# Decoder kernel: gate product in two column groups with a sum on VectorE, pair mask in four row groups, head outputs turned into the score banks, addition of bo at a later place on GpSimd

**Trace summary.** The page is one execution under the profiler, slowest core; times in us unless marked ns, Lnnn a source line. Parts: engine busy times, 40 slices in busy tenths (PEclk is TensorE's granted clock), DMA queues, the critical chain, the costliest instruction groups (busy, mean ns, idle before and its releaser), DMA issues.

```text
span 1797.6 us, 67819 instructions
## 1 busy us (share of the span) xinstructions
PE 1604.6 (89%) x27618; PEld 1283.2 (71%) x27618; DVE 1351.9 (75%) x3323; ACT 860.0 (48%) x2449; POOL 918.3 (51%) x1234
## 2 busy tenths in 40 slices
PE   0788999899999999999999999999999999999974
PEld 0566777677777777777777777777777777777752
DVE  4456787777887778787878878787878788787875
ACT  2144454454554455455545544554555455445542
POOL 1033554555564565456455545654564565456553
PEclk9899999999999999999999999999999999999995
DMA  4022222222222221222222222222222222222110
GB/s 147 30 78 73 67 76 93 72 70 94 70 78 86 81 83 71 93 70 83 81 94 70 77 87 73 90 71 94 70 81 83 91 73 77 87 71 89 68 66 30
DMA packets 53829, 141.14 MB, mean 79 GB/s; under 512 B 8767, under 2 KB 10431, under 8 KB 45578
## 3 DMA queue, kind: packets, MB, share of 16 engines
q1 hardware_dynamic: 53770, 140.31, 23.1%
HBM read 122.98 MB, written 17.30 MB: 78 GB/s over the span
## 4 chain that ended last, share of the span: by engine, by line
PE 48%; ACT 17%; POOL 15%; issue 11%; DVE 8%; SPq 1%; DMA 0%; POOLq 0%; ACTq 0%; DVEq 0%
ACT Dx L640 11%; POOL Dx L752 6%; PE bank L351 5%; PE quad L421 5%; PE bank L359 4%; PE bank L360 4%; PE bank L362 4%; PE quad L408 4%; POOL xr L743 4%; PE bank L478 4%; PE bank L502 3%; PE bank L488 3%; PE bank L447 3%; PE bank L449 3%; DVE x L942 3%
## 5 line engine op out<-in xcount | busy, mean ns | idle before, releaser
L747 POOL TENSOR_TENSOR ex<-ex,w_rec 128x512 f32<-128x512 f32 x64 | 67.1, 1048 | 677.2 <-DVE w_rec L906 677.2
L640 ACT ACTIVATE Dx<-Mb,a_col 128x128 f32<-128x128 f32 x1024 | 311.8, 392 | 3.5 <-DMA Mb<-m_rows 3.5
L767 POOL TENSOR_TENSOR h_rs<-h_ve,half_neg 128x16 f32<-128x16 f32 x64 | 187.7, 2933 | 57.9 <-DVE h_ve L979 57.9
L610 ACT ACTIVATE x1T<-bank 128x512 f32<-128x512 f32 x64 | 38.3, 598 | 335.1 <-PE bank L351 335.1
L752 POOL TENSOR_SCALAR_AFFINE_SELECT Dx<-Dx 128x512 f32<-128x512 f32 x256 | 159.3, 634 | 2.2 <-ACT Dx L640 2.2
L961 DVE SCALAR_TENSOR_TENSOR Dx<-quad,Dx 128x512 f32<-128x512 f32 x256 | 156.5, 666 | 3.9 <-PE quad L466 3.3
L781 POOL TENSOR_TENSOR rs<-ve,half_neg 128x1 f32<-128x1 f32 x192 | 104.5, 544 | 51.2 <-DVE ve L927 51.2
L942 DVE TENSOR_SCALAR x<-r,mv,rs 128x512 f32<-128x512 f32 x64 | 53.7, 838 | 98.5 <-POOL rs L781 98.5
L359 PE MATMUL bank<-wq_high,x_high 128*128 128x512 f32 x256 | 116.9, 457 | 0.0
L359 PE MATMUL bank<-wv_high,x_high 128*128 128x512 f32 x256 | 113.1, 442 | 1.0 <-issue 0.9
L359 PE MATMUL bank<-wk_high,x_high 128*128 128x512 f32 x256 | 113.3, 443 | 0.0
(11 more groups left out here) (163 smaller groups left out, 4546.9 us busy)
## 6 DMA issues: line engine op xcount, KB each, us to landing
Mb<-m_rows SPq DMA_DIRECT2D x64, 1024.0 KB, 4.6
xb<-in_x SPq DMA_DIRECT2D x256, 64.0 KB
xr<-in_x SPq DMA_DIRECT2D x64, 256.0 KB, 4.1
cb<-in_ctx SPq DMA_DIRECT2D x64, 256.0 KB, 2.6
out_dram<-yo SPq DMA_DIRECT2D x64, 256.0 KB, 4.0
Dx<-in_wq SPq DMA_DIRECT2D x4, 256.0 KB, 4.7
Dx<-in_wk SPq DMA_DIRECT2D x4, 256.0 KB, 5.5
Mb<-in_wv SPq DMA_DIRECT2D x4, 256.0 KB, 5.9
```

Source lines behind the costliest of these rows:

```text
L640: last = go(Dx[t.parity()][:, j, n, :], Mb[t.parity()][:, h, :], ACT.Exp, bias=a_col[t.parity()][:, h:h + 1], scale=-1.0)
L767: tt(h_rs[:], h_ve[:], half_neg[:], ALU.pow).then_inc(s.hrs_sb, 1)
```

**Timings so far.**

- median of 3 runs: 1801.04 us (1797.04 to 1804.22)
- profiled execution: 1799.05 us, span 1797.6 us
- TensorE matmuls, busy: 1604.6 us, 89%
- VectorE busy: 1351.9 us, 75%
- ScalarE busy: 860.0 us, 48%
- GpSimd busy: 918.3 us, 51%
- chain that ended last, by engine: PE 48%, ACT 17%, POOL 15%, issue 11%, DVE 8%
- one step in the steady part (start of the x1 transposes, 879.81 to 905.85 us in the chain): 26.04 us
- granted TensorE clock, 200 to 1700 us: 0.99 to 1.00 of full

**Task.**

```
# x, ctx: (64, 128, 512); 16 heads of 32
q, k, v = x @ Wq.T + bq, x @ Wk.T + bk, x @ Wv.T + bv     # then rope on q, k
att = softmax(q k / sqrt(32))          # over the 16 heads of one token: 'bshd,bstd->bsht'
x = layernorm(x + att v @ Wo.T + bo)

# gated cross attention, queries x, keys and values ctx
ig = concat(x, ctx, ctx) @ Wi + bi     # 16 input gates a token
fg = concat(x, ctx, ctx) @ Wf + bf     # 16 forget gates a token
F  = cumsum(log_sigmoid(fg));  log_D = F_s - F_t + ig_t  (t <= s);  D = exp(log_D - rowmax)
C  = (x_h ctx_h / sqrt(32)) * D;  h = C ctx_h / max(|sum C|, exp(-rowmax))
x  = layernorm(x + headnorm(h) * ln_scale)

# feed-forward: the best of 8 experts by a gate, a rank-8 update, then layernorm
```

**Patch.**

- Gate product: the parts of x1 and of ctx become two products of 48 rows each, in the column groups from 0 and from 64, issued in turn. The means of ctx move to rows 16 to 31. ScalarE copies the first with the bias, VectorE adds the second to it (`m_gsum`), and the softplus waits for that sum.
- Pair mask: each of the four 32-row groups has its own copy of the mask's factors, and the four products of one step use one row group each.
- H goes to columns 128 to 259 of the four score banks, copied out by one ScalarE instruction; it waits for the end of the score subtraction of `b` in place of LT. The transpose of the gate sums waits for the copy of HT in place of that of H.
- GpSimd: the addition of bo (`p_xres`) moves from the head of the step to behind the fourth mask; the addition of x1 to r2 (`r_r2`) moves ahead of the first two masks.
- Before the loop: 27 warming products in place of 26, and other memsets.

```diff
             def a_S(t):
...
                 for w in range(4):
-                    mm(quad[:, w, 0:P], pair_l[:], pair_r[:], start=True, stop=True, skip_group_check=True)
+                    rows = slice(32 * w, 32 * w + 32)
+                    mm(quad[:, w, 0:P], pair_l[rows, :], pair_r[rows, :], start=True, stop=True, skip_group_check=True)
...
                 for n in range(CH):
-                    mm(bank[7][0:GM, 0:P], wg_sb[:, 0, n, :], x1T[t.parity()][:, n, :], start=(n == 0), stop=False)
-                for n in range(CH):
-                    last = mm(bank[7][0:GM, 0:P], wg_ctx[:, n, :], cT[t.parity()][:, n, :], start=False,
-                              stop=(n == CH - 1))
+                    mm(bank[7][0:GW, 0:P], wg_sb[:, 0, n, :], x1T[t.parity()][:, n, :], start=(n == 0),
+                       stop=(n == CH - 1), skip_group_check=True, tile_position=(0, 0))
+                    last = mm(bank[7][64:64 + GW, 0:P], wg_ctx[:, n, :], cT[t.parity()][:, n, :], start=(n == 0),
+                              stop=(n == CH - 1), skip_group_check=True, tile_position=(0, 64))
...
             def m_aT(t):
...
-                pe.wait_ge(s.Hs_sb, upto(t, 1))
+                pe.wait_ge(s.HT_sb, upto(t, 1))
...
             def m_HT(t):
...
-                pe.wait_ge(s.gs_sb, upto(t, -1))
+                pe.wait_ge(s.gsum_sb, upto(t, -1))
...
             def m_H(t):
                 pe.wait_ge(s.HT_sb, upto(t))
-                pe.wait_ge(s.LT_sb, upto(t, 3))
+                pe.wait_ge(s.sub_sb, upto(t, -2))
                 for n in range(CH):
-                    last = mm(bank[6 + n // 2][:, (n % 2) * TW:(n % 2 + 1) * TW], HT[:, n, :], head_t[:],
-                              start=True, stop=True)
+                    last = mm(quad[:, n, P:P + TW], HT[:, n, :], head_t[:], start=True, stop=True, skip_group_check=True)
...
             def x_Y(t):
-                pe.wait_ge(s.Hs_sb, upto(t, -3))
+                pe.wait_ge(s.LT_sb, upto(t))
...
             def m_softplus(t):
-                act.wait_ge(s.gs_sb, upto(t))
+                act.wait_ge(s.gsum_sb, upto(t))
...
             def m_Hs(t):
...
-                for m in range(2):
-                    last = go(Hs[:, 2 * m:2 * m + 2, :], bank[6 + m][:, 0:2 * TW].rearrange("p (c n) -> p c n", n=TW),
-                              ACT.Copy)
-                last.then_inc(s.Hs_sb, 1)
+                go(Hs[:], quad[:, :, P:P + TW], ACT.Copy).then_inc(s.Hs_sb, 1)
...
             # gpsimd
             def step(a):
-                if a.real():
-                    p_xres(a)
+                if d.real():
+                    r_r2(d)
                 if c.real():
                     m_mask(c, 0)
                     m_mask(c, 1)
-                if d.real():
-                    r_r2(d)
                 if b.real():
                     rsqrt(b, ve1, rs1, s.ve1_sb, s.rs1_sb, s.x1_sb)
                 if c.real():
                     m_mask(c, 3)
                 if a.real():
+                    p_xres(a)
                     a_scale(a)
...
+            def m_gsum(t):
+                dve.wait_ge(s.gs_sb, upto(t))
+                tt(gs[:], bank[7][64:64 + GW, 0:P], gs[:], ALU.add).then_inc(s.gsum_sb, 1)
...
             # vector, step(a)
                 if e.real():
                     x_shift(e)
+                if b.real():
+                    m_gsum(b)
                 if d.real():
                     r_stats(d)
                 if b.real():
                     m_scan(b)
```

More of the change, by code:

```diff
@@ L36 @@
 GW = 32 + H
-GM = 64 + H
 TW = P + 4
@@ L55 @@
 LAGS = 6
-PADS = 6
+PADS = 5
 PEEL = 10
-WARM = 26
+WARM = 27
 class Tile:
@@ L123, in bass_decoder @@
         head_t = sb("head_t", [P, TW])
[L124 to L128, removed]
+        pair_l = sb("pair_l", [P, P], BF16)
+        pair_r = sb("pair_r", [P, P], BF16)
+        wg_sb = sb("wg_sb", [P, 3, CH, GW])
+        wg_ctx = sb("wg_ctx", [P, CH, GW])
+        bg_sb = sb("bg_sb", [GW, 1])
         lns_sb = sb("lns_sb", [P, E])
@@ L163, in bass_decoder @@
         cT = [sb(f"cT{i}", [P, CH, P]) for i in range(2)]
-        gs = sb("gs", [GM, P])
+        gs = sb("gs", [GW, P])
         g_abs = sb("g_abs", [GW, P])
@@ L171, in bass_decoder @@
         Mb = [sb(f"Mb{i}", [P, H, P]) for i in range(2)]
-        a_col = [sb(f"a_col{i}", [P, GM]) for i in range(2)]
+        a_col = [sb(f"a_col{i}", [P, GW]) for i in range(2)]
         eFM = [sb(f"eFM{i}", [P, H]) for i in range(2)]
@@ L230, in bass_decoder @@
             O_ps Ohigh_sb Olow_sb proj_ps r1_sb st1_sb mv1_sb ve1_sb rs1_sb x1_sb
-            x1T_ps x1T_sb cT_ps cT_sb c1_sb gate_ps gs_sb gabs_sb gexp_sb gln_sb
+            x1T_ps x1T_sb cT_ps cT_sb c1_sb gate_ps gs_sb gsum_sb gabs_sb gexp_sb gln_sb
             Fs_sb a_sb M_sb FM_sb aT_ps acol_sb QK_ps HT_ps HT_sb H_ps Hs_sb sq_sb
@@ L253, in bass_decoder @@
             *[(bias_in[n], bqkv[:, n * E:(n + 1) * E]) for n in range(3)], (bo_sb[:], bo.broadcast_to([P, E])), (id_sb[:], ident),
-            (wg_sb[:, :, :, 0:GW], w_gate.rearrange("(m c p) n -> p m c n", p=P, c=CH)), (bg_sb[0:GW], b_gate),
+            (wg_sb[:], w_gate.rearrange("(m c p) n -> p m c n", p=P, c=CH)), (bg_sb[:], b_gate),
             (lns_sb[:], ln_scale.broadcast_to([P, E])), (wx_sb[:], w_expert.rearrange("(c p) n -> p c n", p=P)),
@@ L368, in p_xT @@
                     pe.wait_ge(s.cT_sb, upto(t, 1))
+                    pe.wait_ge(s.Hs_sb, upto(t, 4))
                 edge(pe, t, (s.r1_sb, 2), (s.x1T_sb, 2))
@@ L415, in a_O @@
                 pe.wait_ge(s.VG_sb, upto(t))
-                edge(pe, t, (s.sub_sb, 0), *[(s.C_sb[j], 2) for j in range(4)])
+                edge(pe, t, (s.Hs_sb, 3), (s.sub_sb, 0), *[(s.C_sb[j], 2) for j in range(4)])
                 for v in range(4):
@@ L446, in m_gate @@
                 for n in range(CH):
-                    mm(bank[7][0:GM, 0:P], wg_sb[:, 0, n, :], x1T[t.parity()][:, n, :], start=(n == 0), stop=False)
-                for n in range(CH):
-                    last = mm(bank[7][0:GM, 0:P], wg_ctx[:, n, :], cT[t.parity()][:, n, :], start=False,
-                              stop=(n == CH - 1))
+                    mm(bank[7][0:GW, 0:P], wg_sb[:, 0, n, :], x1T[t.parity()][:, n, :], start=(n == 0),
+                       stop=(n == CH - 1), skip_group_check=True, tile_position=(0, 0))
+                    last = mm(bank[7][64:64 + GW, 0:P], wg_ctx[:, n, :], cT[t.parity()][:, n, :], start=(n == 0),
+                              stop=(n == CH - 1), skip_group_check=True, tile_position=(0, 64))
                 last.then_inc(s.gate_ps, 1)
             def m_aT(t):
+                pe.wait_ge(s.pads_set, PADS)
                 pe.wait_ge(s.FM_sb, upto(t))
-                pe.wait_ge(s.Hs_sb, upto(t, 1))
-                edge(pe, t, (s.gs_sb, 0), (s.a_sb, 0), (s.HT_sb, 1))
-                nc.tensor.transpose(bank[7][:, 0:GM], gs[:], id_sb[0:GM, 0:GM]).then_inc(s.aT_ps, 1)
+                pe.wait_ge(s.HT_sb, upto(t, 1))
+                edge(pe, t, (s.gsum_sb, 0), (s.a_sb, 0), (s.HT_sb, 1))
+                nc.tensor.transpose(bank[7][:, 0:GW], gs[:], id_sb[0:GW, 0:GW]).then_inc(s.aT_ps, 1)
             def m_QK(t):
@@ L484, in m_H @@
                 pe.wait_ge(s.HT_sb, upto(t))
-                pe.wait_ge(s.LT_sb, upto(t, 3))
-                edge(pe, t, (s.y3_sb, 4), (s.x2T_sb, 2), (s.KT_sb, -2))
+                pe.wait_ge(s.sub_sb, upto(t, -2))
+                edge(pe, t, (s.Hs_sb, 1))
                 for n in range(CH):
-                    last = mm(bank[6 + n // 2][:, (n % 2) * TW:(n % 2 + 1) * TW], HT[:, n, :], head_t[:],
-                              start=True, stop=True)
+                    last = mm(quad[:, n, P:P + TW], HT[:, n, :], head_t[:], start=True, stop=True, skip_group_check=True)
                 last.then_inc(s.H_ps, 1)
@@ L511, in x_Y @@
             def x_Y(t):
-                pe.wait_ge(s.Hs_sb, upto(t, -3))
-                edge(pe, t, (s.LT_sb, 0), (s.x2T_sb, -1), (s.KT_sb, -5))
+                pe.wait_ge(s.LT_sb, upto(t))
+                edge(pe, t, (s.x2T_sb, -1), (s.KT_sb, -5))
                 mm(bank[6][:], LT[:], degen_sb[:], start=True, stop=True).then_inc(s.Y_ps, 1)
@@ L526, in _ @@
             pe.wait_ge(s.center_set, 12)
-            pe.wait_ge(s.mean_set, 6)
+            pe.wait_ge(s.mean_set, 5)
+            pe.wait_ge(s.high_set, 4)
             def step(a):
@@ L614, in m_gs @@
                 edge(act, t, (s.aT_ps, 1))
-                go(gs[:], bank[7][0:GM, 0:P], ACT.Identity, bias=bg_sb[:]).then_inc(s.gs_sb, 1)
+                go(gs[:], bank[7][0:GW, 0:P], ACT.Identity, bias=bg_sb[:]).then_inc(s.gs_sb, 1)
             def m_softplus(t):
-                act.wait_ge(s.gs_sb, upto(t))
+                act.wait_ge(s.gsum_sb, upto(t))
                 go(g_abs[32:GW, :], gs[32:GW, :], ACT.Abs).then_inc(s.gabs_sb, 1)
@@ L629, in m_acol @@
                 edge(act, t, (s.hn1_sb, 2), (s.c1_sb, 2))
```

(28 more changed lines are left out.)

**Forecast.** The prediction took TensorE to bound the steady part; its terms came to 1.35 to 1.4 us a step, with perhaps 0.2 us lost at the scores. It took 1.3 us over 62 steps, 81 us: 1720 us, range 1698 to 1755.

**Effect.** The edit saved 4.0% of the run time.

The changed kernel takes 1728.15 us (median of 4 runs, 1724.01 to 1730.92), the kernel before 1800.52 us beside it. The ratio is 0.9596, 95% interval 0.9568 to 0.9624: 72.4 us less.

A forecast was written before the change was run, and what follows sets the result against it.

The forecast's parts named there:

- TensorE bounds the steady part: Steady steps of 26.04 us follow TensorE's order with short waits; TensorE is busy 89% of the span.
- The 0.41 us wait ahead of the x1 transposes vanishes: With GpSimd's new order x1's reciprocal root starts about 1 us sooner, and TensorE's 0.41 us idle before the transposes goes.
- The addition of bo, forecast to cost nothing: On GpSimd, the moved addition falls into an idle stretch of some 10 us and costs nothing.
- The gate near 0.95 us, 0.8 us less: On TensorE, two overlapping column groups bring the gate product from 0.88 + 0.87 us to near 0.95 us.
- The scores may lose 0.2 us to the C products: VectorE's four C products move up the same 1 us as x1; scores may lose 0.2 us waiting for them.
- The mask's four products fall from 0.33 us to 0.15 to 0.2 us: On TensorE, one row group for each mask product cuts the four from 0.33 us to 0.15 to 0.2 us.
- VectorE's extra sum delays softplus and scan, yet H finds the score subtraction done: The new sum, about 0.28 us, delays softplus and scan; H finds the subtraction done with about 0.3 us to spare.
- H in the score banks gains almost nothing: At the gate transpose, the wait for the Hs copy becomes one for VT, so almost nothing is gained.
- The sum: Terms of 1.35 to 1.4 us a step, scores perhaps losing 0.2; 1.3 us taken over 62 steps, 81 us.
- The way to a slower kernel: Column groups don't overlap and VectorE's 0.3 us sum enters every step: 20 us more, 1821 us; slower by over 0.5%: 0.04.

**Why the prediction came near, and where its terms were off.**

**The main cause.** The kernel went from 1800.5 to 1728.2 us because two things that the start of the scores waits for were shortened together: the gate products on TensorE and the C products on VectorE. The gate products of 80 rows in series became two column groups of 48 rows at once, which would let the mask ahead of the scores start 0.74 us sooner after the product before the gate (0.87 us sooner than 48-row products in one group). And x1 came 1.03 us sooner and the C products behind it 0.84 us, because GpSimd no longer adds bo ahead of x1's reciprocal root. With the gate back in one column group the changed kernel took 1768.8 us, with GpSimd's order back 1773.5 us, with both back 1796.0 us, of the 1800 to 1802 us of the kernel before. The gate is worth 40.7 us with the move and 22.5 us without it (1796.0 less 1773.5), the move 45.3 us with the overlap and 27 us without (1796.0 less 1768.8).

**TensorE bounds the steady part: held, with waits in it.** The prediction added up what TensorE's own sequence loses. The step did fall by that, 26.06 to 24.81 us, and the chain of the changed kernel is TensorE for 80%. But the chain before was TensorE for only 48%, and in the changed kernel TensorE still sits idle 0.45 us a step for the transposed V from VectorE, 0.34 us for its copy by ScalarE, and 0.24 us for the C products.

**The 0.41 us wait ahead of the x1 transposes vanishes: held, slightly undersized.** The transposes moved 0.48 us toward the QK products. In the old kernel the new GpSimd order alone gave 27.7 us. The addition of bo, forecast to cost nothing, did fall into GpSimd's idle time, but onto VectorE's work: it takes 1.44 us in place of 1.29, and the four C products together 2.48 us in place of 2.44. As the scores of the changed kernel wait for the C products, that is some 0.04 us a step.

**The gate near 0.95 us, 0.8 us less: right size.** The sixteen instructions start within 0.81 us, in pairs every 0.11 us. From LT, the transpose ahead of the gate, to the mask it took 1.95 us before; with one C product cut to a quarter, so that the mask waits for TensorE alone, it takes 1.21 us, 0.74 us less.

**The scores may lose 0.2 us to the C products: right in size, 0.24 us, on a wrong step.** The C products were to move up by the same 1 us as x1. They moved 0.84 us, from 2.08 to 1.24 us after the start of the QK products: they need those too, and now start 0.07 us behind their end (895.73 + 1.17, and 896.97). With the last of the four C products cut to a quarter the kernel fell from 1728.2 to 1713.3 us and the mask came 0.24 us sooner. In the kernel before, the gate ended last, by 0.18 us (the C products would have allowed the mask at 4.78 us, it came at 4.96); in the changed kernel the C products do.

**The mask's four products fall from 0.33 us to 0.15 to 0.2 us: right, but the price beside it was left out.** Mask to scores went from 0.32 to 0.16 us. But a gate of 48 rows starts 0.20 us behind the LT transpose, the gate of 80 rows 0.11 us, and gate to mask in series is 1.88 us against 1.84. These 0.13 to 0.15 us were not in the prediction, are already inside the gate's 0.74 us, and are about what the mask gives: with gate overlap and GpSimd's move undone, everything else in place, the kernel was only 5.1 us faster than before (ratio 0.9966, 0.9952 to 0.998).

**VectorE's extra sum delays softplus and scan, yet H finds the score subtraction done: held.** H starts 5.39 us after the scores in both kernels. In the changed one the subtraction ended at 904.63 and H started at 905.24, 0.6 us later, where 0.3 us was forecast.

**H in the score banks gains almost nothing: borne out by the traces.** H to the V transposes went from 3.25 to 3.20 us, and TensorE's wait for the copy of H, 0.41 us ahead of the transpose of the gate sums, is gone, and its wait for VectorE's part of the V transposes grew from 0.18 to 0.45 us. It was not tried alone.

**The sum was the failed step.** Its terms were 1.35 to 1.4 us less 0.2, so 1.15 to 1.2, and 1.3 us was taken without a reason; the step measured 1.25 (0.48 at the x1 transposes, 0.74 at the gate, 0.16 at the mask, 0.24 lost to the C products, and 0.05 each at H and behind the V transposes, which add up to 1.24). The terms as they stood, times 62, would have given 71 to 74 us, closer than the 81 us taken, but by luck: the step was undersized and the count of steps too high. In the two profiles the 52 steps of the steady part gave 63.8 us, the nine before them 12.1; the last two took 1.7 us longer, and the first QK products began 4.3 us later, at a granted clock of 0.88 between 60 and 110 us where the profile of before had 0.99. With 0.2 us less behind the last QK this makes the profiles' 70.1 us. The later start cannot be put down to the change: in the eight profiles the first QK products begin anywhere from 107.3 to 111.7 us, and at 110.6 us in the old kernel with GpSimd's new order alone. The measured 72.4 us are 58 steps of 1.25 us. So 1720 was 8 us low.

**The way to a slower kernel was mispriced.** It was: the groups do not overlap, and VectorE's extra operation enters every step, 1821 us. The groups do overlap. The kernel without overlap, with one column group and an operation of the same size on VectorE, took 1768.8 us. Without overlap the gate would still have left the earlier x1 in place, and the extra operation shows no clear cost: with GpSimd's order back as well the step is 26.03 us, the old one 26.06, while the other things that differ there, the mask's 0.16 us less and the narrower gate's 0.14 us more, nearly cancel.

**What to carry to other kernels.**

Where a stage starts at the later of two chains on different engines, shorten both: one alone gives what the other allows (22.5 or 27 us here), both gave 67.8 us, more than the 49.6 us of the two alone. Before counting a gain on one chain in full, write down when the other one ends, in this kernel and in the changed one. And a slot in the order of an engine that is half idle can be dear: GpSimd was busy 51% of the span, and an addition of 1.3 us in front of a 0.5 us operation cost 27.7 us in the old kernel and 45.3 us in the changed one.

**What the runs showed of the hardware.**

**Entering a narrower product form has a price.** A product with 48 output rows started 0.20 us behind the 72-row transpose in each of the runs with that form, the 80-row product 0.11 us. Products in row groups (QK, mask) and in four column groups (HT) have idle weight loads in front of them with no wait on another engine named ("issue"): 0.36 us at QK and 0.15 us at HT in the changed kernel, 0.18 us at the mask in the kernel with one column group, where the mask waits for no C product. The Trainium skill, "TensorEngine Tiling (Array Packing)", section Key Properties, says that changing the tiling mode drains the TensorE; the 0.09 us between 0.20 and 0.11 agree with that, though no run here separates a drain from other causes of these gaps. The same section says that different tiles can load and multiply in parallel; the trace agrees, 0.11 us for a pair that took 0.22 us in one group.

**Column groups overlap even when issued apart.** With all products of one group issued ahead of all of the other, the second group began 0.48 us after the first, and the gate to the mask took 1.48 us, between 1.88 us in one group and 1.01 us issued in turn (with a C product cut short; the changed kernel's 1.25 us hold 0.24 us of wait for VectorE). The two groups' instructions did not start in the order of the program: the first of the second group started at 901.27, the last of the first at 901.60.

**The addition of bo and the C products ran a little longer where the addition fell onto VectorE's work.** By form, between 800 and 1060 us, in the kernel before with GpSimd's new order alone, where the addition of bo falls onto VectorE's KT and C:

```profile
L960 DVE SCALAR_TENSOR_TENSOR Dx<-quad,Dx 128x512 f32<-128x512 f32 x40 | 24.8, 683 | 0.6
```

```profile
L743 POOL TENSOR_TENSOR xr<-xr,bo_sb 128x512 f32<-128x512 f32 x10 | 14.4, 1445 | 0.0
```

and in the changed kernel with GpSimd's old order, where it does not:

```profile
L962 DVE SCALAR_TENSOR_TENSOR Dx<-quad,Dx 128x512 f32<-128x512 f32 x40 | 24.4, 663 | 0.0
```

The C products took 683 ns in the mean against 663, the addition 1445 against 1292 ns in the kernel before. The first C product, onto which the end of the addition falls, took 690 ns against 646. The other three took 680 against 668 although the addition is over when they run, so the overlap is not shown to be the cause of their part. The Trainium skill, "GPSIMD Engine Reference", section Key points, has the two engines share their SBUF interfaces, with contention where a VectorE instruction runs in a two-port mode or has two SBUF inputs. The C products read one input from SBUF and one from PSUM, so they do not have two SBUF inputs, and still the first ran 44 ns longer; the measurement decides. The addition also overlaps the x1 operation by 0.3 us and the transpose of K, and no run here tells which of these lengthens it. On the path it is small: from the first C product to the mask 2.74 us with the overlap and 2.71 us without.
